# A per-image 7x7 convolution on TensorE: fp16 halves on the whole array, or fp32 on 32x32 tiles of it

## The chip, the cores and the metric

The kernel runs on one core of a Trainium2 chip. The metric is the device time of one execution in microseconds (us), lower being better. TensorE (PE) multiplies; PEld is its weight load, which overlaps PE. VectorE (DVE), ScalarE (ACT) and GpSimd (POOL) do the elementwise work. SyncE (SP) issues the transfers between HBM and SBUF; 16 DMA engines carry them out.

## The reference

x has 4 images of 384 channels of 128x128 pixels, in fp32. Layer 0 adds an attention block over channels to x; the change leaves its arithmetic alone. Layer 1 is what changes:

```python
x_avg = x.mean(axis=(2, 3)); x_max = x.max(axis=(2, 3))
x_w = jax.nn.gelu(x_avg @ w_avg.T + b_avg + x_max @ w_max.T + b_max, approximate=False)
xr = (x_w[:, :, None] * w_mix[None, :, :]).reshape(b, c, 7, 7)
Gx = jnp.sqrt(jnp.sum(xr * xr, axis=(2, 3), keepdims=True))
kern = gamma[None] * (xr * (Gx / (Gx.mean(axis=1, keepdims=True) + EPS))) + beta[None]
out = conv 7x7 of each (image, channel) with its own kern          # pad 3, x -> x + out
...
x = x + _L1_conv_ref(_gn(x), ...)                                  # _gn: group norm, 32 groups
```

The 7x7 weights of one channel are, in every image, the same `w_mix` times a number of that image and channel, plus `beta` in all 49 places. So the convolution of an image is a scaled `w_mix` convolution plus `beta` times a 7x7 box sum.

## The kernel before, in words

Layer 0 runs image by image and writes x + block(x) to `x1_dram` in HBM. Once the last image is through (`batch_done`), layer 1 does three things.

**Tables.** Group norm of layer 1, the gate (`gate_ready`, Gelu) and the scale of each channel and image are worked out in small steps on all engines. The tables are then spread to all partitions through PE (`d4`, `chb`, L1187 and L905). After that `wfold`, the 7x7 weights as two fp16 halves, is spread in 42 rounds: two matmuls on PE (L1196), and a copy out of PSUM by ACT in the even rounds (L910) and by DVE in the odd ones (L1528).

**The loop over channels.** For each of 384 channels ACT makes the normed image twice: `zfull`, scaled for the `w_mix` part (L926), and `ypad` for the box part (L930), 4 instructions each, one for each image; then `zhi`, the fp16 of `zfull` (L933). DVE expands the channel's weights into banded matrices `toep` (L1555), takes the rest `zlo` (L1560), and makes the 7-wide sums along a row (L1562 to L1568). PE multiplies the 128 rows of the image by the bands: 14 matmuls of `zhi` with both halves of the weights (L1211), 7 of `zlo` (L1214), and one fp32 matmul of the box sums (L1217), each with 512 columns (4 images of 128 pixels). DVE scales the result and adds x1 (L1546).

**Transfers.** SP loads `xg`, four channels at a time, with one transfer for each image (L578), and stores `og` in the same form (L589). Each has 128 rows on 128 partitions, with 4 pieces of 512 bytes in a row.

Of the kernel before, what the change touches and what calls it, by code (L numbers as in the profile page):

```python
# [7 lines left out]
F32 = mybir.dt.float32  # L8
# [5 lines left out]
P = 128  # L14
B, C, H, W = 4, 384, 128, 128
HW = H * W
# [52 lines left out]
FOLD = -(-P // K7)  # L69
BAND = FOLD * K7  # L70
CG = 4
NCG = C // CG
XP = W + 2 * PAD
MIN_W = 1e-30
MIN_S = 1e-12
W_TOP = 1024.0
S_TOP = 64.0
assert S_TOP * (GN_SIZE * HW) ** 0.5 < 65504
# [8 lines left out]
def build(nc, x, w_qkv, dw_qkv, chans, w_avg, w_max, w_mix_ch, w_mix_ky,  # L87
          ident_in, member_in, headmask_in, band_in, sel_in,
          to_row_in, from_row_in, out):
    ctx = ExitStack()  # L90
    with ctx:
# [7 lines left out]
        x1_dram = nc.dram_tensor("x1_scratch", (B, C, HW), F32, kind="Internal").ap()  # L99
# [48 lines left out]
        def carve(start, *dims):  # L148
            n = int(np.prod(dims))
            v = arena[:, start:start + n]  # L150
            names = "abcd"[:len(dims)]
            if len(dims) > 1:
                v = v.rearrange(f"p ({' '.join(names)}) -> p {' '.join(names)}",
                                **{k: d for k, d in zip(names, dims)})
            return v, start + n

        def carve16(start, *dims):
            words = -(-int(np.prod(dims)) // 2)
            v = arena[:, start:start + words].bitcast(F16)[:, 0:int(np.prod(dims))]
            names = "abcd"[:len(dims)]  # L160
# [55 lines left out]
        wfold, o = carve16(o, C, 2 * K7, K7)  # L216
        chb, o = carve(o, 4, C, B)

        sig, o = carve(o, C)
        band, o = carve(o, BAND)  # L220
        band16, o = carve16(o, BAND)
        toep, o = carve16(o, 2, 2 * K7, BAND)
        o_tmp = o
        xg, o = carve(o, 2, B, CG, W)
        og, o = carve(o, 2, B, CG, W)
        ypad, o = carve(o, 2, B, XP)
        zfull, o = carve(o, 2, B, W)
        zhi, o = carve16(o, 2, B, XP)
        zlo, o = carve16(o, 2, B, XP)
        s2, o = carve(o, B, XP)  # L230
        s4, o = carve(o, B, XP)
        s6, o = carve(o, B, W)
        box, o = carve(o, 2, B, W)
# [4 lines left out]
        wT, o_l1 = carve(o_tmp, 2, G, C)  # L238
        selk, o_l1 = carve(o_l1, K7, P)
        wky, o_l1 = carve(o_l1, C * K7)  # L240
        selk16, o_l1 = carve16(o_l1, K7, P)
        wky16, o_l1 = carve16(o_l1, 2, C * K7)
        d4, o_l1 = carve(o_l1, 2, P, B)
        wmx, o_l1 = carve(o_l1, G, K7 * K7)
        wsq, o_l1 = carve(o_l1, G, K7 * K7)
        assert o_l1 <= o, o_l1
# [80 lines left out]
        wf_ready = sem("wf_ready")  # L327
        wf_even = sem("wf_even")
        wf_odd = sem("wf_odd")
        wky_hi = sem("wky_hi")  # L330
        wky_split = sem("wky_split")
        wdiv_ready = sem("wdiv_ready")
        wky_scaled = sem("wky_scaled")
        sig_ready = sem("sig_ready")
        sig_set = sem("sig_set")
# [13 lines left out]
        xg_in = [sem(f"xg_in{i}") for i in range(2)]  # L349
        zfull_ready = sem("zfull_ready")  # L350
        yz_ready = sem("yz_ready")
        zlo_ready = sem("zlo_ready")
        toep_ready = sem("toep_ready")
        box_step = sem("box_step")
        box_ready = sem("box_ready")
        conv_ready = sem("conv_ready")
        og_ready = sem("og_ready")
# [6 lines left out]
        x1r = x1_dram.rearrange("b (g p) n -> b p g n", p=P)  # L364
        x1y = x1_dram.rearrange("b c (y w) -> y b c w", w=W)
        outy = out.rearrange("b c y w -> y b c w")
# [33 lines left out]
        def wf_in(t):  # L400
            return ps[:, 2 * (t % 2):2 * (t % 2) + 2, 0:64 * K7].rearrange("p v (c k) -> p c v k", k=K7)

        def wf_out(t):
            r, q = t // 6, t % 6
            return wfold[:, 64 * q:64 * (q + 1), :, r].rearrange("p c (v k) -> p c v k", v=2)
# [14 lines left out]
        def _(sp):  # L420
# [148 lines left out]
            for dst, src in ((wT[:, 0], w_avg), (wT[:, 1], w_max), (wmx, w_mix_ch), (band, band_in)):  # L569
                sp.dma_start(dst, src).then_inc(l1_in, 16)  # L570
            sp.dma_start(selk[0:K7], sel_in).then_inc(l1_in, 16)
            sp.dma_start(wky[0:K7], w_mix_ky).then_inc(l1_in, 16)

            sp.wait_ge(l1_ready, 2)

            def load_x1(s, cols):
                for b in range(B):
                    sp.dma_start(xg[:, s, b], x1y[:, b, cols, :]).then_inc(xg_in[s], 16)  # L578

            for s in range(2):  # L580
                load_x1(s, slice(s * CG, (s + 1) * CG))

            def groups(k, last):
                for s in range(2):

                    sp.wait_ge(og_ready, k * (2 * CG) + CG * (s + 1) + 2)
                    sp.sem_inc(passed, 1)
                    for b in range(B):
                        sp.dma_start(outy[:, b, bass.ds(k * (2 * CG) + s * CG, CG), :], og[:, s, b]).then_inc(og_stored[s], 16)  # L589
                    if not last:  # L590
                        load_x1(s, bass.ds(k * (2 * CG) + (s + 2) * CG, CG))

            with sp.Fori(0, NCG // 2 - 1) as k:
                groups(k, False)
            groups(NCG // 2 - 1, True)
            for s in range(2):
                sp.wait_ge(og_stored[s], 16 * B * (NCG // 2 + 1))


        @block.gpsimd  # L600
        def _(pool):
# [61 lines left out]
            pool.wait_ge(l1_ready, 2)  # L663
            nc.gpsimd.memset(ypad, 0.0).then_inc(pads_zero, 1)
            nc.gpsimd.memset(zhi, 0.0).then_inc(pads_zero, 1)
            nc.gpsimd.memset(zlo, 0.0).then_inc(pads_zero, 1)
# [3 lines left out]
        def _(act):  # L670
# [215 lines left out]
            act.wait_ge(l1_in, 16 * 6)  # L886
# [4 lines left out]
            act.sem_inc(wf_even, 1)  # L891
            act.wait_ge(wky_scaled, 1)
            A(wky16[0:K7, 0], wky[0:K7], ACT.Copy).then_inc(wky_hi, 1)
# [6 lines left out]
            act.wait_ge(sig_ready, 1)  # L900
            A(sig, ps[:, 4, 0:C], ACT.Copy).then_inc(sig_set, 1)
            for t in range(4 * G):
# [5 lines left out]
            for t in range(0, 6 * K7, 2):  # L908
                act.wait_ge(wf_ready, t + 1)
                A(wf_out(t), wf_in(t), ACT.Copy).then_inc(wf_even, 1)  # L910
            act.wait_ge(chb_set, 4 * G + 2)
            act.wait_ge(wf_even, 3 * K7 + 1)
            act.sem_inc(l1_ready, 1)
            act.wait_ge(pads_zero, 3)
            with act.Fori(0, NCG // 2) as k:
                for s in range(2):
                    for c in range(CG):
                        K = k * (2 * CG) + (CG * s + c)
                        if c == 0:
                            act.wait_ge(xg_in[s], k * (16 * B) + 16 * B)  # L920

                        act.wait_ge(box_ready, K + 1)
                        act.wait_ge(conv_ready, K + 1)
                        act.sem_inc(passed, 1)
                        for b in range(B):
                            ins = A(zfull[:, c % 2, b], xg[:, s, b, c, :], ACT.Identity,  # L926
                                    bias=chb[:, 3, bass.ds(K, 1), b], scale=chb[:, 2, bass.ds(K, 1), b])
                        ins.then_inc(zfull_ready, 1)
                        for b in range(B):
                            A(ypad[:, c % 2, b, PAD:PAD + W], xg[:, s, b, c, :], ACT.Identity,  # L930
                              bias=chb[:, 1, bass.ds(K, 1), b], scale=chb[:, 0, bass.ds(K, 1), b])
                        act.wait_ge(zfull_ready, K + 1)
                        A(zhi[:, c % 2, :, PAD:PAD + W], zfull[:, c % 2], ACT.Copy).then_inc(yz_ready, 1)  # L933
# [3 lines left out]
        def _(pe):  # L937
# [227 lines left out]
            pe.wait_ge(l1_in, 16 * 6)  # L1165
            pe.wait_ge(batch_done, B)

            pe.wait_ge(diag_ready, B + 1)
            mm(ps[:, 0, 0:C], ones[:], diag[:].rearrange("p g c -> p (g c)"), start=True, stop=True).then_inc(wdiv_ready, 1)
# [12 lines left out]
            pe.wait_ge(diag_ready, B + 2)  # L1182
            mm(ps[:, 4, 0:C], ones[:], diag[:].rearrange("p g c -> p (g c)"), start=True, stop=True).then_inc(sig_ready, 1)
            for t in range(4 * G):
# [5 lines left out]
            pe.wait_ge(wky_split, 1)  # L1190
            for t in range(6 * K7):
                r, q = t // 6, t % 6

                pe.wait_ge(wf_odd if t % 2 else wf_even, t // 2 + 1)
# [446 lines left out]
```

## Time and profile before

| | us |
|---|---|
| median of 3 runs | 8895.66 (8894.32 to 8899.72) |
| the profiled execution | 8909.9 |
| its span, from the first instruction to the last | 8908.1 |
| layer 0, up to the first step of layer 1 | 6666.9 |
| from there to the first matmul of the loop over channels (42.1 + 97.8 + 10.8) | 150.7 |
| the loop over channels (6817.6 to 8899.6) | 2082.0 |
| its end, with the last stores | 8.5 |

The times of the table's lower rows are the borders of stretches of the profiled execution, in us from the start of its span. A row of the profile with "xN" stands for N instructions; an fp32 matmul leaves two records. "Granted clock" is the share of full speed that TensorE was allowed.

### The profile page before, as it was taken

To read this page: it belongs to the slowest core of one execution; us is meant where nothing else is said; L and a number is where in the kernel's file an instruction comes from. 1 tells how busy PE (TensorE), PEld (TensorE's weight loads), DVE (VectorE), ACT (ScalarE), POOL (GpSimd) and SP (SyncE) were. 2 spreads that over 40 slices of the span, in tenths; PEclk is the share of its full clock that TensorE was granted. 3 is DMA by queue.
4 is the path that set the end of the run, shared out by engine and by line. 5 is a ranking of instruction groups with operands and counts; after the bars stand their busy time and mean duration, and the time that the engine had idled before them with its cause. 6 is when DMAs were issued, how large, how long until landed. Compare 5 with 4: busy or idle time off the path is not lost.

```text
span 8908.1 us, 125207 instructions
## 1 busy us (share of the span) xinstructions
PE 7843.2 (88%) x35840; PEld 4082.0 (46%) x35840; DVE 7938.0 (89%) x8369; ACT 5643.3 (63%) x9499; POOL 3928.6 (44%) x1549
## 2 busy tenths in 40 slices
PE   4888888888988797888879888888886999999999
PEld 2444544445554443554444445455442444444444
DVE  5999997889999797999988799999787999999999
ACT  2777774367777544777763477777436666666666
POOL 3888880078888305888860288888100000000000
PEclk7999998899999898999989899999897999999999
DMA  3111106701111392111118501110451333333333
GB/s 153 41 43 43 43 29 222 250 38 43 38 40 43 115 310 79 39 40 43 43 58 266 177 38 43 43 40 36 153 201 38 94 100 98 94 95 101 96 94 94
DMA packets 656276, 813.56 MB, mean 91 GB/s; under 512 B 25038, under 2 KB 420302, under 8 KB 654293
## 3 DMA queue, kind: packets, MB, share of 16 engines
q1 hardware_dynamic: 655964, 810.11, 27.8%
q8 instruction: 109, 1.79, 0.1%
q14 instruction: 203, 1.66, 0.1%
HBM read 508.02 MB, written 301.99 MB: 91 GB/s over the span
## 4 chain that ended last, share of the span: by engine, by line
PE 40%; issue 25%; POOL 23%; ACT 7%; DVE 4%; POOLq 0%; ACTq 0%; DVEq 0%; DMA 0%; SPq 0%
PE ps L1211 13%; POOL arena L644 9%; POOL arena L638 7%; PE ps L989 7%; PE ps L1214 7%; PE ps L1217 4%; POOL arena L627 4%; PE ps L971 3%; PE ps L1115 3%; POOL arena L615 2%; ACT arena L750 2%; ACT arena L692 2%; ACT ps L739 1%; DVE ps L1306 1%; PE ps L1002 1%
## 5 line engine op out<-in xcount | busy, mean ns | idle before, releaser
L1306 DVE SCALAR_TENSOR_TENSOR ps<-arena,dw,ps 128x1024 f32<-128x1024 f32 (+1 forms) x3136 | 3818.3, 1274 | 461.9 <-ACT ps L739 438.8
L989 PE MATMUL ps<-arena 128*128 128x512 f32 x6912 | 3269.4, 615 | 270.3 <-POOL arena L615 257.1
L644 POOL TENSOR_TENSOR arena<-arena 128x1024 f32<-128x1024 f32 (+1 forms) x1024 | 2403.3, 2347 | 913.2 <-ACT arena L750 854.9
L989 PEld LDWEIGHTS ps<-arena 128*128 128x128 f32 x6912 | 1290.9, 197 | 1592.5 <-issue 1492.3
L1211 PE MATMUL ps<-arena 128*128 128x512 f16 x5376 | 1232.8, 380 | 14.5 <-ACT arena L933 14.5
L728 ACT ACTIVATE arena<-ps,bias_u 128x512 f32<-128x512 f32 x1152 | 783.4, 680 | 589.8 <-PE ps L989 583.8
L1115 PE MATMUL ps<-arena 128*128 128x512 f32 x2304 | 1053.4, 603 | 5.5 <-ACT arena L861 5.5
L926 ACT ACTIVATE arena<-arena 128x128 f32<-128x128 f32 x1536 | 633.6, 484 | 662.1 <-issue 649.7
L615 POOL TENSOR_TENSOR arena<-arena 128x1536 f32<-128x1536 f32 x128 | 439.8, 3437 | 1389.9 <-ACT arena L709 1389.9
L750 ACT ACTIVATE arena<-arena,dw 128x1024 f32<-128x1024 f32 (+1 forms) x768 | 872.6, 1137 | 173.1 <-POOL arena L644 173.1
L1211 PEld LDWEIGHTS ps<-arena 128*128 128x128 f16 x5376 | 521.9, 97 | 790.6 <-issue 221.8
L638 POOL TENSOR_SCALAR arena<-arena,dw 128x1024 f32<-128x1024 f32 (+1 forms) x256 | 723.5, 2826 | 26.3 <-POOL arena L644 26.3
L739 ACT ACTIVATE ps<-arena,dw 128x1024 f32<-128x1024 f32 (+1 forms) x448 | 497.4, 1110 | 250.1 <-DVE arena L1306 249.7
L1214 PE MATMUL ps<-arena 128*128 128x512 f16 x2688 | 645.9, 379 | 0.0
L1115 PEld LDWEIGHTS ps<-arena 128*128 128x128 f32 x2304 | 422.7, 192 | 471.8 <-issue 470.4
L930 ACT ACTIVATE arena<-arena 128x128 f32<-128x128 f32 x1536 | 627.6, 480 | 0.0
L1002 PEld LDWEIGHTS ps<-ident,arena 128*128 128x128 f32 x3048 | 382.7, 144 | 526.3 <-issue 374.9
L1002 PE MATMUL ps<-ident,arena 128*128 128x128 f32 x3048 | 475.3, 279 | 119.8 <-ACT arena L776 112.4
L971 PE MATMUL ps<-arena,to_row 128*32 128x128 f32 x6144 | 287.6, 371 | 329.2 <-ACT arena L692 329.2
L1306 DVE SCALAR_TENSOR_TENSOR arena<-arena,dw,ps 128x1024 f32<-128x1024 f32 (+1 forms) x448 | 566.9, 1265 | 0.4
L1009 PE MATMUL ps<-arena 128*128 128x144 f32 (+1 forms) x3072 | 517.2, 306 | 2.3 <-ACT arena L844 2.3
L876 ACT ACTIVATE std<-ps,eps_gn 128x128 f32<-128x128 f32 x128 | 47.1, 368 | 729.7 <-PE ps L1126 729.7
(178 smaller groups left out, 9314.6 us busy)
## 6 DMA issues: line engine op xcount, KB each, us to landing
arena<-in_x SPq DMA_DIRECT2D x224, 768.0 KB, 5.7
arena<-in_x SPq DMA_DIRECT2D x64, 1536.0 KB, 6.5
arena<-v_scratch SPq DMA_DIRECT2D x128, 768.0 KB, 6.5
x_scratch<-arena SPq DMA_DIRECT2D x128, 768.0 KB, 4.5
arena<-x_scratch SPq DMA_DIRECT2D x384, 256.0 KB, 4.2
out<-arena SPq DMA_DIRECT2D x384, 256.0 KB, 3.0
v_scratch<-arena SPq DMA_DIRECT2D x180, 512.0 KB, 2.6
arena<-in_x SPq DMA_DIRECT2D x12, 2048.0 KB, 7.2
```

What stands on the lines that cost most here:

```text
L638: nc.gpsimd.tensor_scalar(part, ubuf[:, m, r0 + dy:r1 + dy, dx:dx + W], dw[:, m, 3 * dy + dx:3 * dy + dx + 1], None, ALU.mult).then_inc(po ...
L644: nc.gpsimd.tensor_tensor(acc, acc, part, ALU.add).then_inc(pool_step, 1)
L728: A(ubuf[:, m, 2 + ROWS_T * j:2 + ROWS_T * (j + 1), 1:W + 1], ps[:, 4 + t % 2, :].rearrange("p (r w) -> p r w", w=W), ACT.Identity, bias=b ...
L750: A(prod[:, z % 2, r0 * W:r1 * W].rearrange("p (r w) -> p r w", w=W), ubuf[:, m, r0 + dy:r1 + dy, dx:dx + W], ACT.Copy, scale=dw[:, m, 3 * ...
L926: ins = A(zfull[:, c % 2, b], xg[:, s, b, c, :], ACT.Identity, bias=chb[:, 3, bass.ds(K, 1), b], scale=chb[:, 2, bass.ds(K, 1), b])
L930: A(ypad[:, c % 2, b, PAD:PAD + W], xg[:, s, b, c, :], ACT.Identity, bias=chb[:, 1, bass.ds(K, 1), b], scale=chb[:, 0, bass.ds(K, 1), b])
L989: ins = mm(ps[:, 4 + t % 2, :], wc[:, k, P * m:P * (m + 1)], xin[:, odd, k, TILE * j:TILE * (j + 1)], start=(k == 0), stop=(k == G - 1))
L1002: ins = pe.transpose(ps[:, 6, P * (x - xs[0]):P * (x - xs[0] + 1)], accs[:, odd, 2 * g + q, W * r:W * (r + 1)], ident[:])
L1115: ins = mm(ps[:, s + a, :], at[:, k, P * a:P * (a + 1)], vin[:, j, k], start=(k == 0), stop=(k == G - 1))
L1211: mm(res, toep[:, c % 2, plane, 0:P], zhi[:, c % 2, :, kx:kx + W], start=(plane == 0), stop=False)
L1214: mm(res, toep[:, c % 2, kx, 0:P], zlo[:, c % 2, :, kx:kx + W], start=False, stop=False)
L1306: V.scalar_tensor_tensor(out=dst if last else acc, in0=ubuf[:, m, r0 + dy:r1 + dy, dx:dx + W], scalar=dw[:, m, 3 * dy + dx:3 * dy + dx + 1 ...
```

## The change

Layer 1's convolution is cut otherwise. The 128 rows of an image are cut into four strips of 26 output rows (`OUT_Y`) that read 32 input rows (`WIN_Y`), with 24 rows left over. One unit is four channels (c) by four strips (r), so 16 matmuls whose weights are 32x26, each on a 32x32 tile of the array of its own: the strip chooses the rows of the array, the channel its columns. Four such units and a fifth, with the 24 rows left over of all 16 channels, make a supergroup (`SG` = 16 channels, `UNITS` = 5); there are 24.

In a unit ACT makes only `y`, the normed strips (16 instructions). PE runs 7 matmuls of 512 columns for each of the 16 tiles for the `w_mix` part, all in fp32, into PSUM banks 0 to 3, and four more into banks 4 to 7: `pick`, which passes x1 through, and three box parts, of `y` and of the sums of 2 and of 4 neighbours that GpSimd makes (`s2`, `s4`). DVE scales the first part into `og` and adds the second.

The banded matrices come ready from HBM (`toep`), since they no longer hold a scale, so `wfold` and its spreading go. `x1_dram` now has the images of a channel side by side. SP issues for each unit 4 loads (one for each strip) and 16 stores (one for each channel and image), and for each supergroup 4 loads of `toep`. The first strip begins three rows above the image, so its load has 29 rows; the loads of the rows left over have 27.

```diff
+WIN_Y = 32
+OUT_Y = WIN_Y - K7 + 1
+NY = P // WIN_Y
+LAST_Y = NY * OUT_Y
+LAST_WIN = H - LAST_Y + PAD
+SG = CG * NY
+NSG = C // SG
+UNITS = NY + 1
...
-        x1_dram = nc.dram_tensor("x1_scratch", (B, C, HW), F32, kind="Internal").ap()
+        x1_dram = nc.dram_tensor("x1_scratch", (C, B, HW), F32, kind="Internal").ap()
...
+        x1y = x1_dram.rearrange("c b (y w) -> y (c b) w", w=W)
...
+            def load_toep(m, par):
+                for r in range(NY):
+                    sp.dma_start(toep[WIN_Y * r:WIN_Y * (r + 1), par].rearrange("p q c k j -> p q (c k j)"),
+                                 toep_in[bass.ds(m * NY, NY)].rearrange("q i n -> i q n")).then_inc(toep_in_sem[par], 16)
+
+            def load_window(m, k):
+                for r in range(NY):
+                    if k < NY:
+                        lo, n, first = max(0, PAD - OUT_Y * r), WIN_Y, m * SG + CG * k
+                        row = OUT_Y * r - PAD + lo
+                    else:
+                        lo, n, first = 0, LAST_WIN, m * SG + CG * r
+                        row = LAST_Y - PAD
+                    sp.dma_start(xw[WIN_Y * r + lo:WIN_Y * r + n, k], x1y[row:row + n - lo, bass.ds(first * B, CG * B)]
+                                 ).then_inc(xw_in[k], 16)
+
+            def store(m, k, s):
+                for c in range(CG):
+                    for b in range(B):
+                        if k < NY:
+                            n = OUT_Y
...
+                        sp.dma_start(dst, og[WIN_Y * c:WIN_Y * c + n, s, :, b, :]).then_inc(og_stored[s], 16)
+
+            load_toep(0, 0)
+            sp.wait_ge(pads_zero, 1)
+            for k in range(UNITS):
+                load_window(0, k)
+
+            def units(m, par, half, last):
...
+                for k in range(UNITS):
+                    if not last:
+
+                        sp.wait_ge(rest_done, m * UNITS + (k + 3))
+                        sp.sem_inc(passed, 1)
+                        load_window(m + 1, k)
+                    sp.wait_ge(summed, m * UNITS + (k + 2))
+                    sp.sem_inc(passed, 1)
+                    store(m, k, (par * UNITS + k) % 2)
...
+                    nc.gpsimd.tensor_tensor(flat[1][:, 0:n - 1], flat[0][:, 0:n - 1], flat[0][:, 1:n], ALU.add).then_inc(pair_ready, 1)
+                    pool.wait_ge(pair_ready, m * UNITS + (k + 1))
+                    pool.sem_inc(passed, 1)
+                    nc.gpsimd.tensor_tensor(flat[2][:, 0:n - 3], flat[1][:, 0:n - 3], flat[1][:, 2:n - 1], ALU.add).then_inc(quad_ready, 1)
...
+            def accumulate(bank, weights, moving, start, stop):
+                for r in range(NY):
                     for c in range(CG):
...
+                        ins = mm(ps[WIN_Y * c:WIN_Y * c + OUT_Y, bank + r, :].rearrange("p (b w) -> p b w", b=B),
+                                 weights(r, c), moving(r, c), start=start, stop=stop)
...
+                    dve.wait_ge(conv_done, m * UNITS + (k + 1))
+                    dve.wait_ge(og_stored[s], half * (16 * SG * UNITS) + 16 * SG * ((par * UNITS + k) // 2 + 1))
+                    dve.sem_inc(passed, 1)
+                    V.tensor_tensor(og[:, s], conv, gain, ALU.mult).then_inc(scaled, 1)
+                    dve.wait_ge(rest_done, m * UNITS + (k + 3))
+                    dve.wait_ge(scaled, m * UNITS + (k + 2))
+                    dve.sem_inc(passed, 1)
+                    V.tensor_tensor(og[:, s], og[:, s], rest, ALU.add).then_inc(summed, 1)
```

On SP's queue, this stood in the loop over channels where the loads for one group of four channels end and the stores of the next begin (`out_0` is the output, `x1_scratch` is `x1_dram`; a shape is rows x pieces x elements):

```order
L578 ISA
L578 DMA arena<-x1_scratch 128x4x128
L586 REGISTER_ALU
L589 ISA [waits og_ready]
L589 DMA out_0<-arena 128x4x128
```

The rows now at the same place begin with the last store of a unit. Behind it come the four loads for the unit five units ahead, and the first of the next 16 stores:

```order
L583 DMA out_0<-arena 26x4x128
L599 REGISTER_ALU
L571 ISA [waits rest_done]
L571 DMA arena<-x1_scratch 29x16x128
L571 ISA
L571 DMA arena<-x1_scratch 32x16x128
L571 ISA
L571 DMA arena<-x1_scratch 32x16x128
L571 ISA
L571 DMA arena<-x1_scratch 32x16x128
L583 ISA [waits summed]
L583 DMA out_0<-arena 26x4x128
```

Four stores and four loads of 128 rows for four channels have become 16 stores of 26 rows and four loads of 29 and 32 rows. The loads now stand ahead of the unit's stores; before, they followed them.

On PE, one channel of the loop before was this:

```order
L1211 MATMUL ps<-arena 128x512 [waits og_ready,toep_ready,yz_ready]
L1211 MATMUL ps<-arena 128x512 x13
L1214 MATMUL ps<-arena 128x512 [waits zlo_ready]
L1214 MATMUL ps<-arena 128x512 x6
L1216 REGISTER_ALU
L1217 MATMUL ps<-arena 128x512 [waits box_ready]
```

One unit of the loop now is this (26x512 is 26 output rows by 512 columns):

```order
L1208 MATMUL ps<-arena 26x512 [waits yw_ready,scaled]
L1208 MATMUL ps<-arena 26x512 x111
L1208 MATMUL ps<-arena 26x512 [waits summed]
L1208 MATMUL ps<-arena 26x512 x15
L1208 MATMUL ps<-arena 26x512 [waits boxw_ready]
L1208 MATMUL ps<-arena 26x512 x15
L1208 MATMUL ps<-arena 26x512 [waits pair_ready]
L1208 MATMUL ps<-arena 26x512 x15
L1208 MATMUL ps<-arena 26x512 [waits quad_ready]
L1208 MATMUL ps<-arena 26x512 x15
```

The 22 matmuls of a channel have become 176 of a unit, and those on the box sums now wait for GpSimd's two sums one after the other.

## Rows read from the trace of the kernel before

**Rows 1.** The head of the profile page.

```profile
span 8908.1 us, 125207 instructions
```

**Rows 2.** Stretches: length; busy PE, PEld, DVE, ACT, POOL; granted clock; DMA share; GB/s.

```profile
6666.90:6709.00 42.10, 29.40 (x89) 18.60 (x90) 21.79 (x57) 14.05 (x24) 0.00 (x0) 0.62 0.10 34
6709.00:6806.80 97.80, 34.18 (x84) 5.50 (x83) 76.03 (x21) 76.80 (x22) 0.00 (x0) 0.52 0.00 0
...
6817.60:8899.60 2082.00, 2081.94 (x8826) 926.33 (x8827) 2010.29 (x2686) 1423.02 (x3448) 0.00 (x0) 1.00 0.35 95
```

**Rows 3.** Timeline of one channel: start, duration, engine, line, operation, out<-in, count.

```profile
6836.07 3.21 PE L1211 MATMUL ps<-arena 128*128 128x512 f16 x14
...
6836.53 1.65 ACT L926 ACTIVATE arena<-arena 128x128 f32<-128x128 f32 x4 [1.71 <-issue]
...
6840.63 1.02 PE L1217 MATMUL ps<-arena 128*128 128x512 f32 x2
...
6841.49 3.20 PE L1211 MATMUL ps<-arena 128*128 128x512 f16 x14
```

**Rows 4.** Timeline of layer 0, PE alone: fp32 matmuls with 128 and 32 output columns.

```profile
173.34 2.83 PE L971 MATMUL ps<-arena,to_row 128*32 128x128 f32 x96 [1.26 <-ACT arena L692]
...
5902.51 7.89 PE L989 MATMUL ps<-arena 128*128 128x512 f32 x18
...
5910.67 0.59 PE L989 MATMUL ps<-arena 128*128 128x512 f32 x1
```

**Rows 5.** Instruction groups of GpSimd, forms apart: count, busy us, mean ns, idle before.

```profile
L644 POOL TENSOR_TENSOR arena<-arena 128x1024 f32<-128x1024 f32 x960 | 2269.5, 2364 | 851.3 <-ACT arena L750 796.3
L615 POOL TENSOR_TENSOR arena<-arena 128x1536 f32<-128x1536 f32 x128 | 439.8, 3437 | 1389.9 <-ACT arena L709 1389.9
L608 POOL MEMSET arena<- 128x11700 f32 x1 | 9.8, 9847 | 0.0
```

**Rows 6.** Timeline of layer 0, DVE: one input from PSUM, 1536 elements.

```profile
6516.02 1.75 DVE L1425 TENSOR_TENSOR arena<-arena,ps 128x1536 f32<-128x1536 f32 x1 [1.41 <-PE ps L1135]
```

**Rows 7.** Timeline of SP's queue: 8 loads at the start, then one group's stores and loads.

```profile
6807.08 5.45 SPq L578 DMA_DIRECT2D arena<-x_scratch  x8
...
6844.66 2.34 SPq L589 DMA_DIRECT2D out<-arena  x4
...
6847.20 2.88 SPq L578 DMA_DIRECT2D arena<-x_scratch  x4
```

**Rows 8.** The store's line: durations in ns (min/median/max), then us to landing.

```profile
L589 SPq DMA_DIRECT2D out<-arena x384: 372/407/760, 6844.7 to 8904.1; - x192
L589 SPq FUSED_REGOPS  x376: 37/37/51, 6844.5 to 8863.0; - x188
...
DMA to landing us min/median/max: 2.3/3.0/3.9
```

**Rows 9.** DMA from 6807 to 6817 us: busy tenths in 40 slices, packets, share.

```profile
DMA  0000144999998799999999999999999998421000
...
DMA packets 4224, 2.10 MB, mean 210 GB/s; under 512 B 128, under 2 KB 4224, under 8 KB 4224
...
q1 hardware_dynamic: 4224, 2.10, 78.5%
```

**Rows 10.** DMA from 7000 to 8800 us.

```profile
DMA packets 350717, 174.17 MB, mean 97 GB/s; under 512 B 10631, under 2 KB 350717, under 8 KB 350717
...
q1 hardware_dynamic: 350717, 174.17, 35.2%
```

**Rows 11.** DMA from 6667 to 6680 us: packets, and two of the six transfers.

```profile
DMA packets 604, 1.42 MB, mean 110 GB/s; under 512 B 78, under 2 KB 334, under 8 KB 597
...
arena<-in_w_mix_ky SPq DMA_DIRECT2D x1, 73.5 KB
...
arena<-in_sel SPq DMA_DIRECT2D x1, 24.5 KB
```

**Rows 12.** What SP's queue waited for, 1450 to 1850 us: us, times, longest.

```profile
SPq L551 <- DMA x_scratch<-arena: 24.6, 26, 1.5
```

More of the change, by code:

```diff
@@ L398, in rows_turned_by, with supergroups @@
             return [r for r in range(rows_of(i)[0], RB) if (6 * r + 5) // 4 == k]
[L400 to L405, printed above, removed]
+        def supergroups(eng, body, ahead=False):
+            with eng.Fori(0, NSG // 2 - ahead) as k:
+                for par in range(2):
+                    body(k * 2 + par, par, k, False)
+            if ahead:
+                for par in range(2):
+                    body(NSG - 2 + par, par, NSG // 2 - 1, par == 1)
         pooled = (l1v[:, 0], l1v[:, 1])
@@ L600, in _ @@
+            supergroups(sp, units, True)
+            for s in range(2):
+                sp.wait_ge(og_stored[s], 16 * SG * (NSG * UNITS // 2 + 1))
         @block.gpsimd
@@ L936, in _ @@
+            supergroups(act, units)
         @block.tensor
@@ L1180, in _ @@
             ins.then_inc(gxm_ready, 1)
-            pe.wait_ge(diag_ready, B + 2)
-            mm(ps[:, 4, 0:C], ones[:], diag[:].rearrange("p g c -> p (g c)"), start=True, stop=True).then_inc(sig_ready, 1)
-            for t in range(4 * G):
+            for t in range(3 * G):
                 pe.wait_ge(d4_ready, t + 1)
@@ L1220, in _ @@
+            supergroups(pe, units)
         @block.vector
@@ new lines, in _ @@
+            dve.wait_ge(chb_set, 3 * G + 2)
+            for r in range(NY):
+                rows = slice(WIN_Y * r, WIN_Y * (r + 1))
+                for v in range(2):
+                    V.tensor_copy(chl[rows, v], chb[rows, v].rearrange("p (m r c) b -> p m r c b", r=NY, c=CG)[:, :, r])
+                ins = V.tensor_copy(so[rows], chb[rows, 2].rearrange("p (q c) b -> p q c b", c=CG)[:, :, r])
+            then(ins)
+            V.tensor_scalar(chl[:, 1], chl[:, 1], inside[:, 0:1], None, ALU.mult)
@@ new lines, in units @@
+            def units(m, par, half, last):
+                for k in range(UNITS):
+                    s = (par * UNITS + k) % 2
+                    if k < NY:
+                        gain = so[:, bass.ds(m * NY + k, 1)].unsqueeze(3).broadcast_to([P, NY, B, W])
+                    else:
+                        gain = so[:, bass.ds(m * NY, NY)].unsqueeze(3).broadcast_to([P, NY, B, W])
+                    conv, rest = (ps[:, bank:bank + NY, :].rearrange("p r (b w) -> p r b w", b=B) for bank in (0, NY))
+                    dve.wait_ge(conv_done, m * UNITS + (k + 1))
[6 more added lines that the diff above has]
+                    V.tensor_tensor(og[:, s], og[:, s], rest, ALU.add).then_inc(summed, 1)
+                    if k == 0 and not last:
+                        box_weights(m + 1, 1 - par)
```

365 lines of the change are left out of this document (131 added, 234 removed).

## The prediction

> **What bounds the kernel now.** I read busy time by stretch first. Layer 1 begins at 6666.9 us. Its small steps take 42 us, and the 42 rounds that spread `wfold` take 98, with TensorE at half its clock (0.52 granted) and ACT and DVE copying in turn [rows 2]. Then comes the loop over channels: 2082 us, PE busy for all of it at full clock, DMA only 35% [rows 2]. The timeline of one channel shows how: 14 fp16 matmuls, later one in fp32, and the next channel starts 5.42 us after the last, 6841.49 - 6836.07 [rows 3]. 384 channels at 5.42 are the 2081 us. PE alone sets this loop; all that waits there waits for PE. So the change is worth what PE saves, unless something else becomes slower than 5.42 us for a channel, or 21.7 us for a unit of four.
>
> **PE now.** An fp32 matmul of 512 columns leaves two records. 18 such records take 7.89 us and one alone 0.59, so they follow one another by (7.89 - 0.59) / 17 = 0.43 us, and a matmul takes 0.86 [rows 4]. A unit has 176: 151 us one after the other, 9.4 us if 16 tiles run at once. Layer 0 already uses four tiles side by side: 48 fp32 matmuls of 128 columns, each on 32 columns of the array, take 2.83 us, where 48 x 0.86 / 4 = 10.3 would be needed one by one [rows 4]. So four column tiles with different data run at once; no row has tiles on different rows of the array. From below a unit takes 9.4 us, from above, if only the columns count, 151 / 4 = 38. The 96 records in 2.83 us also bound the issue: 29.5 ns for a record, 352 records in a unit, 10.4 us [rows 4]. I take 10.4: a strip has its own partitions, its own moving data and its own PSUM bank, as a column tile has its own columns.
>
> The Trainium skill ("TensorE: Matmul & The Clock Gate", Part 3) has 16 such tiles 10.6 times as fast as one after the other. By that a unit would take 151 / 10.6 = 14 us, an estimate, still less than the 21.7 of before; this trace shows only the four.
>
> **The other engines, for a unit.** ACT needs 1.65 us for 4 instructions of this size [rows 3]; 16 make 6.6 us at most. GpSimd's sums of 2144 elements: (3437 - 2364) / 512 = 2.1 ns for an element, so 3437 + 608 x 2.1 = 4.7 us each, 9.4 for both [rows 5]. DVE has two instructions of 2048 elements from PSUM, 1.75 x 2048 / 1536 = 2.3 us each [rows 6]. All lie beside one another, with `y` double-buffered, so none passes 10.4.
>
> **SP and the DMA engines.** SP issued a load or store in 0.37 to 0.41 us with about 0.1 of address work ahead of it [rows 8]; four stores filled 6847.20 - 6844.66 = 2.54 us, 0.63 each, some of it waiting [rows 7]. So 0.49 to 0.63; I take 0.55. 16 stores are 8.8 us, and 4 loads at 0.6 are 2.4. With 0.2 for waits, SP alone comes to 11.4 us for a unit.
>
> That holds if each transfer is spread over the 16 DMA engines, and this is where I think it fails. A transfer ends with one small packet on each engine that carried it. The 8 loads of 128 rows left 128 packets under 512 B, 16 each [rows 9]. The six small loads at 6667 us left 78: four have 128 rows, two (`in_sel` and `in_w_mix_ky`) have 7, and 4 x 16 + 2 x 7 = 78 [rows 11]. So a transfer of 7 rows runs on 7 engines: rows are dealt out, equally many to each. 32 rows go on 16 engines, 26 on 13, 24 on 12, 27 on 9. But 29 has no divisor from 2 to 16. If equal shares are a must, the load of 29 rows, 464 packets of 512 B, runs on one engine. The trace shows no count that tells equal shares from nearly equal ones (15 engines); I take equal, because both counts that it has are.
>
> The Trainium skill ("DMA: Bandwidth & Descriptors", "Why a DMA increments its semaphore by 16 and not by 1") says that it is the largest number up to 16 that divides the slowest dimension of both sides, and that 127 partitions land on one engine. The trace agrees at 128 and at 7. By that rule the sum is the one below; by nearly equal shares it would be that of the first rival.
>
> A packet of 512 B occupies an engine for 0.352 x 16 x 1800 / 350717 = 28.9 ns in the loop [rows 10] and 0.785 x 16 x 10 / 4224 = 29.7 ns in the burst [rows 9]; I take 29. How far may SP run ahead of an engine? The 8 loads put 256 packets on each engine and were issued in 5.45 us; data began 1.1 us in, so some 150 packets were done and about 105 waiting, and the last loads of that burst took longer to issue [rows 7, 9]. I take 100 (60 to 130): beyond that SP stands.
>
> A unit on SP, for four of five:
> - the 29-row load: 1.1 us to start, then 364 packets until 100 are left, 10.6: 11.7
> - three 32-row loads, 32 packets each behind the 100: 96 x 29 ns = 2.8
> - 16 stores: 8.8; engine 0 has 100 + 16 x 8 packets left in them, 6.6 us, so it runs dry
> - waits 0.2
>
> That is 23.5 us, more than PE's 10.4 and more than the 21.7 of before. The fifth unit has 4 loads on 9 engines (192 packets each, 3.0 beyond what runs ahead) and 16 stores: 12.0. The four loads of `toep` take 2.4. A supergroup takes 4 x 23.5 + 12.0 + 2.4 = 108.4 us.
>
> Behind SP's 29-row load stand the unit's 16 stores; DVE waits for them (`og_stored`) before it writes `og` again, PE for DVE (`scaled`), ACT for PE. All become idle together, and PE, busy less than half the time, may drop to half clock as it did at 0.52 [rows 2]: 20.8 us for a unit, still under 23.5.
>
> **What else moves.** The 98 us of `wfold` go, and 11 us of loading x1 before the loop. The first tables come at 6709 or a little sooner; the 12 small copies that are added lie beside the loads. SP issues tables and `toep` until about 6673 and waits for the memset of `xw`, 10240 x 9847 / 11700 = 8.6 us from 6667 [rows 5], so its five first windows run from 6675.5 for 4 x 14.5 + 3 = 61 us, to 6737. ACT starts sooner, but SP can't store before. The new order of `x1_dram` changes where 128 stores of layer 0 land, not their size; priced at nothing, since the wait for a landed store was 24.6 us in 26 times in the busiest stretch, 0.9 each [rows 12]. A us more for each would cost 128.
>
> **Sum.** 6737 + 23 x 108.4 + 58 (the last supergroup without loads, 5 units at 11.5) + 3.0 for the last stores to land [rows 8] = 9291, against a span of 8908.1 [rows 1]. The profiled execution took 1.8 us more than its span and lies 14.2 above the median of the runs, so the median would be 9291 + 1.8 - 14.2, about 9280 (+4.3%). Its own range: stores at 0.49 or 0.63, 130 or 60 packets ahead, 28.9 or 29.7 ns give 21.6 to 26.3 us for a unit, 99.8 to 120.7 for a supergroup, so 9080 to 9570.
>
> **The rivals.**
> - *The load of 29 rows is spread* (15 engines, or 16). Then SP's 11.4 us and PE's 10.4 are the pace: a supergroup takes 5 x 11.6 + 2.4 = 60.4, the loop starts at 6726, and 6726 + 24 x 60.4 - 12 = 8164 (-8.2%). For it: nothing in the trace shows 29 rows. Against: the counts. The point from which it decides: with 6737 + 23 x S + 61 = 8908 the supergroup S is 91.7 us, so it is faster wherever a unit of the first four takes less than (91.7 - 14.4) / 4 = 19.3.
> - *One engine is the bound, but SP is not held*, because the queue is deeper than the burst shows. Engine 0 carries 4 x (464 + 96) + 192 + 5 x 128 = 3072 packets in a supergroup, 89 us, and 3 for `toep`: 6737 + 23 x 92 + 58 + 3 - 12 = 8902 (+0.1%). Against: the issue time that grew within the burst.
> - *Strips don't run at once.* A unit then takes 38 us on PE, 120 units 4560, and the whole about 11,260. For it: only column tiles are shown.
>
> **Chances.** My forecast 0.76; spread 0.12; deep queue 0.07, half of it on either side; strips 0.05. The runs differ by 0.06%, and 0.2% is about what can be told from no change. So faster 0.155, same 0.02, slower 0.825. From 8880 to 9580 lie nearly all of the forecast's chance and over half of the deep queue's, 0.8 together.
>
> **What would show it.** Right: in the loop PE is busy about half the time (more if its clock falls), DMA share falls below 0.35 while the loop is longer, the line of the 29-row load takes some 11 us to issue while others take 0.4 to 1, small packets number one for such a load, and the chain of waits runs through SP and DMA. PE's 16 tiles start in bursts with 0.43 us between. Wrong: the 29-row load is issued in 0.5 us and leaves 15 or 16 small packets; or PE stays busy throughout with matmuls of one strip after those of another.

## The result, and the profile after

The changed kernel takes 9464.4 us (median of 4 runs, 9460.31 to 9471.18); the kernel before took 8895.0 beside it. The ratio is 1.0641, with a 95% interval from 1.0622 to 1.0659. Forecast were 9280 us (+4.3%) and a range of 8880 to 9580: direction and mechanism held, and the time lies 184 us above the forecast.

The head of the page after, and four groups of its instructions (count, busy us, mean ns, idle before and what ended it):

```profile
span 9458.4 us, 189445 instructions
...
L1208 PE MATMUL ps<-arena 32*26 32x512 f32 x42240 | 1632.3, 677 | 1126.4 <-issue 953.5
...
L944 ACT ACTIVATE arena<-arena 128x128 f32<-128x128 f32 x1920 | 752.6, 480 | 1989.5 <-PE ps L1208 1957.7
...
L1549 DVE TENSOR_TENSOR arena<-ps,arena 128x2048 f32<-128x2048 f32 x120 | 275.0, 2292 | 2116.0 <-DMA out<-arena 2048.3
L686 POOL TENSOR_TENSOR arena<-arena 128x2143 f32<-128x2143 f32 x120 | 450.9, 3758 | 1848.9 <-ACT arena L944 1848.9
```

Every engine but PE idles for more of the loop than it works. The stretches, with the columns of [rows 2]: the loop, then its last part, in which nothing is loaded any more:

```profile
6739.10:9400.00 2660.90, 1548.34 (x39784) 954.01 (x39776) 566.51 (x249) 720.76 (x1840) 858.72 (x229) 0.78 0.41 94
9400.00:9458.40 58.40, 46.98 (x1408) 35.75 (x1408) 20.88 (x10) 12.56 (x32) 21.05 (x6) 0.91 0.38 99
```

PE was busy for all of the 2082 us of the loop before [rows 2]; now for 1548 of 2661, 58%. Who holds all up is seen in SP's queue. Its timeline for one supergroup, as in [rows 7] (L560 loads `toep`, L571 the windows, L583 stores):

```profile
8019.02 2.42 SPq L560 DMA_DIRECT2D arena<-in_toep  x4
8021.80 17.79 SPq L571 DMA_DIRECT2D arena<-x_scratch  x4
8039.83 9.77 SPq L583 DMA_DIRECT2D out<-arena  x16
8049.95 13.33 SPq L571 DMA_DIRECT2D arena<-x_scratch  x4
8063.53 10.08 SPq L583 DMA_DIRECT2D out<-arena  x16
8073.97 13.69 SPq L571 DMA_DIRECT2D arena<-x_scratch  x4
8087.90 8.85 SPq L583 DMA_DIRECT2D out<-arena  x16
8097.10 13.65 SPq L571 DMA_DIRECT2D arena<-x_scratch  x4
8111.01 10.43 SPq L583 DMA_DIRECT2D out<-arena  x16
8121.76 2.57 SPq L571 DMA_DIRECT2D arena<-x_scratch  x4
8124.58 8.62 SPq L583 DMA_DIRECT2D out<-arena  x16
8136.26 1.77 SPq L560 DMA_DIRECT2D arena<-in_toep  x4
```

SP never pauses for long. Four loads that begin with one of 29 rows take 13.3 to 13.7 us to issue, and 17.79 behind the loads of `toep`; the four of 27 rows take 2.57. The line of the four loads at 8049.95 (shortest, median, longest issue in ns):

```profile
L571 SPq DMA_DIRECT2D arena<-x_scratch x4: 253/1010/10508, 8050.0 to 8062.3; - x4
```

One issue of the four takes 10.5 us. In order of time it is the second: the 29-row load itself went out in 0.25 us, and the load behind it was held. So it was for all 92 such pairs in the loop: 0.25 us for the 29-row load each time, and 10.3 us or longer for the one behind it. What the DMA engines did meanwhile (busy tenths and GB/s in 40 slices from 8051.5 to 8060.5 us):

```profile
DMA  0000000000000400000000000000000000000030
GB/s 23 20 23 20 20 14 23 20 20 18 18 18 18 91 18 18 18 18 18 18 18 18 18 18 18 18 16 18 18 18 18 18 18 18 18 18 18 18 91 18
DMA packets 330, 0.20 MB, mean 22 GB/s; under 512 B 0, under 2 KB 328, under 8 KB 328
```

A flat 18 GB/s is 512 bytes in 28 ns, about the packet time of one engine in [rows 10]. 328 such packets in 9 us, one every 27 ns, and none of the small packets that end a transfer: one engine works and 15 have nothing. (The two peaks of 91 are the other 2 packets, blocks of instructions.) Who waited in the loop, and the shares of the chain that ended last, by line (columns as in [rows 12]):

```profile
DVE arena L1549 <- DMA out<-arena: 2040.4, 108, 44.2
ACT arena L944 <- PE ps L1208: 1937.2, 113, 38.7
POOL arena L686 <- ACT arena L944: 1775.8, 113, 37.2
...
PE ps L1208 <- issue: 944.9, 105, 18.4
```

```profile
by line: SPq L571 48.9%; SPq L583 29.1%; issue 13.5%; PE ps L1208 5.6%; SPq L560 1.7%; POOL arena L675 0.3%; DVE arena L1549 0.2%; SPq L599 0.1%; DMA out<-arena 0.1%; DVE arena L1553 0.1%; SPq L600 0.1%; SPq L603 0.1%; SPq L385 0.0%; SPq L5
```

DVE waits for stores, PE for DVE, ACT for PE, POOL for ACT, and all of it for SP, whose loads and stores are 78% of the chain. The profile puts most of PE's idle time down to `issue`, as if it had waited for nothing, but the times show the wait. PE began 0.1 us after the end of the DVE instruction that sets `scaled`:

```profile
8051.12 2.29 DVE L1549 TENSOR_TENSOR arena<-ps,arena 128x2048 f32<-128x2048 f32 x1 [24.42 <-DMA out<-arena]
8053.51 14.35 PE L1208 MATMUL ps<-arena 32*26 32x512 f32 x352 [13.08 <-issue]
```

Of PE's 422 us of stops between 7000 and 8000, 410 end in this way, with an increment of `scaled`.

### The profile page after: what moved, and what is told of

It reads as the page before. It is cut to its first block, busy times and chain, and to the rows that moved or that the text cites. A ratio compares the mean times of both kernels' runs of the same rounds, so it can differ in the third digit from the quotient of the medians.

```text
span 9458.4 us, 189445 instructions
## 1 busy us (share of the span) xinstructions
PE 7341.2 (78%) x69154; PEld 4153.7 (44%) x69154; DVE 6439.2 (68%) x5908; ACT 4886.8 (52%) x7937; POOL 4839.0 (51%) x1788
## 4 chain that ended last, share of the span: by engine, by line
issue 32%; SPq 24%; POOL 22%; PE 13%; ACT 6%; DVE 4%; POOLq 0%; ACTq 0%; DVEq 0%; DMA 0%
SPq L571 14%; POOL arena L655 9%; SPq L583 9%; POOL arena L649 7%; PE ps L1003 6%; POOL arena L638 3%; PE ps L985 3%; POOL arena L626 2%; ACT arena L775 2%; PE ps L1208 2%; ACT arena L717 2%; ACT ps L764 1%; DVE ps L1331 1%; PE ps L1016 1%; PE ps L1023 1%
## 5 line engine op out<-in xcount | busy, mean ns | idle before, releaser
L1208 PE MATMUL ps<-arena 32*26 32x512 f32 x42240 | 1632.3, 677 | 1126.4 <-issue 953.5
L944 ACT ACTIVATE arena<-arena 128x128 f32<-128x128 f32 x1920 | 752.6, 480 | 1989.5 <-PE ps L1208 1957.7
L1208 PEld LDWEIGHTS ps<-arena 32*26 32x26 f32 x42240 | 1014.1, 104 | 1744.4 <-issue 1504.7
L1549 DVE TENSOR_TENSOR arena<-ps,arena 128x2048 f32<-128x2048 f32 x120 | 275.0, 2292 | 2116.0 <-DMA out<-arena 2048.3
L686 POOL TENSOR_TENSOR arena<-arena 128x2143 f32<-128x2143 f32 x120 | 450.9, 3758 | 1848.9 <-ACT arena L944 1848.9
L717 ACT ACTIVATE arena<-arena,cur 128x1024 f32<-128x1024 f32 x384 | 471.0, 1231 | 35.3 <-DVE cur L1337 35.3
```

Of the source, the lines that this page charges most:

```text
L944: ins = A(y[:, s, B * c + b, PAD:PAD + W], xw[:, k, B * c + b, :], ACT.Identity, bias=bias, scale=scale)
L1208: ins = mm(ps[WIN_Y * c:WIN_Y * c + OUT_Y, bank + r, :].rearrange("p (b w) -> p b w", b=B), weights(r, c), moving(r, c), start=start, stop ...
```

## The experiments

My theory was that of the prediction: the 29-row load keeps one DMA engine, and SP, which issues in order, stands behind it. The rivals: SP's 20 issues a unit are the pace anyway; PE's tiles are; the place of the rows matters, not their number. A time without an interval is that of a single run.

**The cause taken away, twice.** `e1_32rows` loads 32 rows for strip 0 and multiplies the three above the image by zero (two of the 96 loads, outside the loop, keep 29); `e2_16and13` brings the 29 rows by two DMAs.

```diff
+        x1p = x1_all[0:C * B * HW].rearrange("(c y w) -> y c w", y=H, w=W)
...
+                    if lo and not (isinstance(m, int) and k == 0):
+                        sp.dma_start(xw[0:WIN_Y, k], x1p[0:WIN_Y, bass.ds(first * B, CG * B)]).then_inc(xw_in[k], 16)
+                        continue
...
+            V.memset(chb[0:PAD, 0], 0.0)
```

> The load of strip 0 brings 32 rows in place of 29: three rows that lie ahead of the image in x1_scratch come along and are multiplied by a scale and bias of zero. Number of loads and stores unchanged. My theory (the 29-row load runs on one DMA engine and SP, which issues in order, stands behind it): four loads go out in about 2.5 us as the 27-row ones do in the changed kernel's timeline, 16 stores in 8.9 to 10.1, so a unit takes about 12.2 us, a supergroup 63.5 in place of 116.4, the time about 8230 us (8150 to 8350). Rival 1 (20 issues a unit on SP, or the small stores, set the pace by themselves): the time stays above 9300. Rival 2 (PE's tiles are the pace once loads are quick, at the 14.35 us that a unit's matmuls took in the loop of the changed kernel): about 8480, PE busy throughout.

```diff
-                    sp.dma_start(xw[WIN_Y * r + lo:WIN_Y * r + n, k], x1y[row:row + n - lo, bass.ds(first * B, CG * B)]
+                    for a, e in ((lo, lo + 16), (lo + 16, n)) if lo else ((0, n),):
+                        sp.dma_start(xw[WIN_Y * r + a:WIN_Y * r + e, k], x1y[row + a - lo:row + e - lo, bass.ds(first * B, CG * B)]
```

> The 29 rows are loaded by two DMAs, of 16 and of 13 rows; same rows, one issue more in four of five units. My theory: both spread (16 and 13 small packets), nothing is held, each unit takes 0.5 us more on SP than with 32 rows: about 8275 us (8190 to 8390). Rival 1 (SP's issues set the pace): slower than the changed kernel, 9464 + 4 x 0.5 x 24 = about 9510. If what matters is not the count of rows but the place they come from (the halo of strip 0), nothing changes: 9464 to 9510.

Measured: 8439.0 us with 32 rows (ratio to the kernel before 0.9485, 0.9469 to 0.9501) and 8529.2 in two parts (0.9583, 0.9567 to 0.9599). Three rows more that nobody needs save 1025 us of 9464, and the same 29 rows from the same place, brought in two parts, save 935: it is their number that counts, and not their place. SP's timeline with 32 rows (L574 is the load of strip 0, L576 the other three):

```profile
7744.56 0.34 SPq L574 DMA_DIRECT2D arena<-x_scratch  x1
7745.09 2.13 SPq L576 DMA_DIRECT2D arena<-x_scratch  x3
7747.48 7.83 SPq L588 DMA_DIRECT2D out<-arena  x16
```

Four loads now take 2.7 us. But both times lie 210 to 250 us above what I expected: a supergroup takes 72.4 us in place of 63.5 (7000.8 to 7724.3 for ten). The second rival holds in part: PE is the pace then. `e7_interleaved` to `e10_stores_alone` follow this up.

**The dose.** `e3_23rows` and `e4_25rows` load fewer rows for strip 0 (the second has 25 in the same place):

```diff
+                        if r == 0:
+                            n = lo + 23
```

> Strip 0 loads 23 rows in place of 29; its last six rows are left out of the computation. 23 has no divisor from 2 to 16. My theory: still one engine, 368 packets in place of 464, so 96 x 29 ns = 2.8 us less in each of four units: a supergroup of about 105, the time about 9200 us (9100 to 9300), one small packet for such a load. Rival (rows are dealt out nearly equally, and 29 was held for another reason): about 8230, with 12 to 16 small packets for it.

> Strip 0 loads 25 rows in place of 29; its last four rows are left out of the computation. 25 has the divisor 5. My theory: five engines with 80 packets each, 2.3 us, of which 1 to 2 us hold SP: a unit of about 13.5, the time about 8370 us (8200 to 8500), five small packets for such a load; so faster by some 800 us than with 23 rows, though it moves more. Rival (the time goes by the bytes or rows of that load): slower than with 23 rows, between that run and 9464.

Measured: 9239.0 us with 23 rows, within what I expected, and 8564.4 with 25, which is 194 us above the 8370 that I expected, as the times with 32 rows and in two parts were. The load that brings less is slower by 675 us. SP's timeline with 23 rows, then with 25:

```profile
7715.38 11.34 SPq L573 DMA_DIRECT2D arena<-x_scratch  x4
...
7736.39 10.53 SPq L573 DMA_DIRECT2D arena<-x_scratch  x4
```

```profile
7725.40 7.37 SPq L573 DMA_DIRECT2D arena<-x_scratch  x4
...
7743.29 2.91 SPq L573 DMA_DIRECT2D arena<-x_scratch  x4
```

23 rows hold SP for 2.7 us less than 29, as 96 packets fewer should (2.8). How many engines a load uses can be counted. Each of these answers spans ten supergroups, so 40 loads of strip 0 with 29, 23, 25, 32 and 16 + 13 rows, in this order (the packets under 512 B are the small ones that end a transfer):

```profile
DMA packets 197724, 109.66 MB, mean 94 GB/s; under 512 B 13200, under 2 KB 192394, under 8 KB 197514
```

```profile
DMA packets 193872, 107.69 MB, mean 100 GB/s; under 512 B 13199, under 2 KB 188542, under 8 KB 193662
```

```profile
DMA packets 195331, 108.37 MB, mean 136 GB/s; under 512 B 13360, under 2 KB 190000, under 8 KB 195120
```

```profile
DMA packets 200249, 110.63 MB, mean 153 GB/s; under 512 B 13800, under 2 KB 194920, under 8 KB 200040
...
q8 instruction: 149, 2.44, 1.6%
```

```profile
DMA packets 198850, 109.67 MB, mean 143 GB/s; under 512 B 14320, under 2 KB 193520, under 8 KB 198640
```

The other transfers of ten supergroups end in 640 x 13 + 160 x 12 + 160 x 16 + 40 x 9 = 13,160 small packets (stores of 26 and 24 rows, loads of 32 rows and of `toep`, loads of 27 rows). What is left for one load of strip 0 is 40 / 40 = 1, 39 / 40 or about 1, 200 / 40 = 5, 640 / 40 = 16, and 1160 / 40 = 29 = 16 + 13. (The count hangs by a few packets on where the stretch is cut: with 23 rows 13,199, and 13,202 when it ends 0.1 us later.) So it is the largest divisor up to 16. The Trainium skill ("DMA: Bandwidth & Descriptors", "Why a DMA increments its semaphore by 16 and not by 1") gives this rule for the slowest dimension of both sides, and these totals come out by it for nine numbers of rows (27 on 9 engines, 24 on 12, 26 and 13 on 13, 32 and 16 on 16, 25 on 5, 29 and 23 on one).

**The first unit's extra.** `e5_no_toep` loads `toep` for the first two supergroups alone (`load_toep(m + 1, 1 - par)` taken out of the loop, `load_toep(1, 1)` put ahead of it).

> The changed kernel, with toep loaded for the first two supergroups alone and used over; later supergroups get weights of other channels, so that part of the computation is left out. My theory: behind the four loads of toep the first window loads of a supergroup took 17.8 us to issue in place of 13.3 to 13.7, because the 1.5 MB of toep go through the same DMA engines ahead of the 29 rows; so without them 4.4 us of that and 2.4 us of their own issue go in each of 23 supergroups: 9464 - 156 = about 9308 us (9280 to 9340). Rival (the first unit is long for another reason, such as its wait for the unit before): only the issue goes, 9464 - 55 = 9409.

Measured: 9303.8 us, where I expected 9308 and the rival 9409. The first four loads of a supergroup take 13.99 us, like the others; in the changed kernel they took 17.79:

```profile
7734.99 13.99 SPq L571 DMA_DIRECT2D arena<-x_scratch  x4
```

**Another issuer.** In `e6_from_act` ACT issues the 29-row loads.

```diff
+            def load_first(m, k):
+                act.dma_start(xw[PAD:WIN_Y, k], x1y[0:WIN_Y - PAD, bass.ds((m * SG + CG * k) * B, CG * B)]).then_inc(xw_in[k], 16)
...
+                    if k >= 2 and not last:
+                        load_first(m + 1, k - 2)
...
+                    act.wait_ge(rest_done, m * UNITS + (NY + 2))
+                    act.sem_inc(passed, 1)
+                    load_first(m + 1, NY - 1)
```

> The changed kernel, with the 29-row loads issued by ACT in the loop, each as soon as its buffer is free; SP issues all the others as before. My theory (the load keeps one engine, and it held SP because SP issues in order): ACT isn't held, since its next load comes a unit later, and SP's queue is free, but the one engine has 3072 packets of 29 ns in a supergroup, 89 us, and toep's share, about 5: 6737 + 23 x 94 + 60 = about 8960 us (8850 to 9100), the engine busy throughout. Rival 1 (the transfer keeps all engines or every queue from going on, whoever issues it): 9400 to 9500. Rival 2 (only SP's order mattered and the engine's load doesn't): as with 32 rows, 8440 to 8540.

Measured: 8926.9 us, close to the 8960 for one engine as the bound. But one step of my reason was wrong: ACT is held. Its line for these loads, from 7000 to 8200 us (shortest, median, longest issue):

```profile
L934 ACTq DMA_DIRECT2D arena<-x_scratch x53: 217/16629/20837, 6983.8 to 8185.7; - x53
```

By that the one DMA engine is still behind with the last such load when the next one comes, and whoever issues it stands, SP or ACT; what the move to ACT gave is that SP's other loads and all stores went on meanwhile. A supergroup took 92.1 us (7022.8 to 7943.9 for ten) and the time is 0.3% above the kernel before; the prediction put the break-even at 91.7.

**What holds PE once the loads are quick.** `e7_interleaved` is the 32-row version with another order on SP; in `e8_four` the loops also have four supergroups in their bodies in place of two.

```diff
+                for k in range(UNITS):
+                    sp.wait_ge(summed, m * UNITS + (k + 2))
+                    sp.sem_inc(passed, 1)
+                    for c in range(CG):
+                        if not last:
+                            load_window(m + 1, k, [c])
+                            if k < NY and c == 2:
+                                load_toep(m + 1, 1 - par, [k])
+                        store(m, k, (par * UNITS + k) % 2, [c])
```

> The 32-row version, with SP's work of a unit in another order: one strip's window load, then four stores, four times; toep's four loads go one to each of the first four units. With 32 rows PE's weight loads stood still 103 times for more than 0.9 us, 257 us in all, with no semaphore to wait for, and not once in the last supergroup, which has no loads. My theory: PE's instructions are fetched by the same DMA engines and come late while a burst of loads fills them; spread out, the bursts are a quarter as long, and over half of the 257 us go, with some more for the clock that falls behind each stop: about 8270 us (8180 to 8340). Rival (the stops belong to the number of PE's instructions, not to the loads): 8439 within 30 us. PE without stops would take 11.3 us a unit, 32 ns a record: 120 units from 6700 on are 8060.

> The interleaved version, with four supergroups in the body of each loop in place of two: 5 branches back on PE in place of 11. In the 32-row run such a branch held PE for 5.5 us and the matmuls behind it for 2.9 more. My theory: 6 x 8.5 = 51 us less than the interleaved version, about 8220 us (8130 to 8300). Rival (instructions are fetched no faster in a straight run than behind a branch): no difference from the interleaved version.

Measured: 8365.0 us (0.9400, 0.9385 to 0.9416) and 8347.7 (0.9382, 0.9367 to 0.9398). Better than 8439, but by 74 where I expected 170, and by 17 more where I expected 51. A good part was given back in a new wait. One thing that PE waited for in `e8_four`, 7000 to 8200 us:

```profile
PE ps L1208 <- DMA arena<-in_toep: 105.8, 16, 9.7
```

`toep`'s last quarter, issued in the fourth unit, was late for the next supergroup. `e9_toep_early` issues it in the first two units:

```diff
-                            if k < NY and c == 2:
-                                load_toep(m + 1, 1 - par, [k])
+                            if k < 2 and c % 2:
+                                load_toep(m + 1, 1 - par, [2 * k + c // 2])
```

> As the run with four supergroups in a loop's body, but toep's four loads go out in the first two units, two in each, in place of one in each of four. In that run PE waited for toep's load at the start of a supergroup, 105.8 us in 16 supergroups from 7000 to 8200, since its last quarter was issued in the fourth unit while SP was a unit behind. My theory: that wait, which took back what the shorter bursts had given, goes: 6.6 us in each of 23 supergroups, 8348 - 150 = about 8200 us (8160 to 8270). Rival (PE would have stood still there anyway, for instructions or for ACT, which starts after the same event): 8320 to 8350.

Measured: 8279.1 us (0.9297, 0.9281 to 0.9312), the fastest version of this study, 7.0% less than the kernel before and 12.5% less than the changed one. The wait for `toep` is gone, but only 69 of the 150 us came: other stops of PE grew in its place (see the table below). `e10_stores_alone` is the 32-row version without a load in the loop:

> The 32-row version with SP's order of the changed kernel, without any load in the loop: the windows of the first supergroup and toep of the first two are used over, so the rest of the computation is left out; all stores stay. My theory (PE's instructions come late because of the loads' traffic): no stops of over 0.9 us without a semaphore but for those at branches, a unit of 352 records at 32 to 35 ns, 11.4 to 12.5 us, 11 branches at 8.5: 8160 to 8290 us. Rival (the stops belong to the number of instructions): as with the loads, 8410 to 8440.

Measured: 8156.5 us, just below the 8160 to 8290 that I expected. How long PE's weight loads stood still from 7000 to 8000 us in `e9_toep_early`, in the 32-row version and without loads (us, times, longest):

```profile
PEld ps L1208 <- issue: 249.4, 425, 5.4
```

```profile
PEld ps L1213 <- issue: 297.7, 369, 6.7
```

```profile
PEld ps L1208 <- issue: 75.8, 77, 4.6
```

As `issue` can hide a wait, here are the same stops (over 0.15 us) sorted by PE's own records: by the semaphore whose increment had just ended a wait of PE's, a branch, or neither.

| us of 7000 to 8000 | all | neither | branch | `toep` | `scaled` |
|---|---|---|---|---|---|
| 32 rows (`e1_32rows`) | 297.7 | 251.1 | 41.1 | 0 | 5.5 |
| `e7_interleaved` | 247.4 | 114.7 | 6.9 | 119.3 | 6.5 |
| `e8_four` | 251.2 | 141.3 | 0 | 108.0 | 1.9 |
| `e9_toep_early` | 249.4 | 192.2 | 15.9 | 0 | 41.3 |
| without loads (`e10_stores_alone`) | 75.8 | 42.5 | 33.3 | 0 | 0 |

(A stop with both a wait and a branch stands under the wait.) So the other order of the loads did cut the stops with neither by over half, and the wait for `toep` took that back. In `e9_toep_early` those stops grew again, and a new wait came for `scaled`, that is for DVE, which stood longer for the stores, as the first of these rows shows beside that of `e8_four`:

```profile
DVE arena L1550 <- DMA out<-arena: 316.4, 42, 11.4
```

```profile
DVE arena L1550 <- DMA out<-arena: 125.3, 19, 8.4
```

And the same millisecond in stretches, 32 rows and then without loads:

```profile
7000.00:8000.00 1000.00, 869.98 (x24251) 546.72 (x24233) 323.53 (x152) 436.91 (x1114) 521.48 (x139) 0.93 0.74 153
```

```profile
7000.00:8000.00 1000.00, 966.37 (x29463) 754.20 (x29444) 397.18 (x185) 525.69 (x1340) 628.23 (x168) 0.97 0.28 75
```

Without loads PE ran 29,463 records in place of 24,251 with the same program for PE and the same stores. So the stops belong to the loads and not to the number of instructions. Stores that come late because SP is busy with loads are not the reason: with 32 rows only 5.5 of the 297.7 us end with `scaled`. The packets in the trace point to the fetch of instructions. In that millisecond of the 32-row version PE has 71 stops of over 0.9 us, and 69 of them end 1.1 to 2.1 us after a block of 16 KB has come through the queue of instructions; by chance one in five would, since a block comes every 4.8 us. Why a block is late, and how it waits in a DMA engine, no row shows.

## Why the prediction came out as it did

**The mechanism was right**: one engine for 29 rows, SP held behind it, all others idle behind SP's stores. Counts, dose and both ways of taking it away agree. **Its place was one instruction off**: I wrote that the 29-row load would take some 11 us to issue. It takes 0.25, and the next load 10.5. For the sum that is the same. PE's tiles did start in steps at the head of a unit, but mostly 0.85 us apart and not 0.43, at the lower clock.

**The size.** A supergroup took 116.4 us (1163.8 for ten, 7087.2 to 8251.0) in place of 108.4. By the terms of the sum, with the mean of the 21 whole supergroups from 6800 to 9400 us in SP's timeline:

| a supergroup, us | forecast | measured |
|---|---|---|
| four loads of the first unit | 14.5 | 17.95 |
| four loads of units 2 to 4 | 43.5 | 40.9 |
| four loads of the fifth unit | 3.0 | 2.6 |
| 80 stores | 44.0 | 48.1 |
| `toep`, issue | 2.4 | 2.3 |
| waits and pauses | 1.0 | 4.6 |
| sum | 108.4 | 116.4 |

The term that failed in kind is `toep`: I priced its four issues and nothing behind them. Its 1.5 MB pass the engines ahead of the 29 rows and hold SP for 17.95 - 13.64 = 4.3 us more; without it 160.6 / 23 = 7.0 us went from a supergroup, 2.3 + 4.3 and a pause. The held loads elsewhere were 0.9 us shorter than forecast, 30 packets of 29 ns: by that SP ran some 130 packets ahead and not 100, an estimate that puts the whole difference there. The stores were too cheap at 0.55: 9.6 us for 16. Most take 0.31 us and the address work, but the first of each 16 took 1.24 us to issue in the median, and about one more of them was held. And pauses between SP's phases are 0.3 each, 1.6 at the end of a supergroup, not 0.2 a unit.

**The ends.** SP's first 20 loads ended at 6738.6, forecast 6736.5, but by two errors that cancel: they began 12 us sooner than I put the end of GpSimd's memset, and took 75.6 us in place of 61. The 23rd supergroup took 108 us on SP in place of the others' 116.4 and ended at 9407.8. The rest took 51 us in place of 61, since PE had by then run 1.6 units of the last supergroup. 6739 + 22 x 116.4 + 108 + 51 = 9459, the span within a us. So the sum was 167 us short of the span; the other 17 of the 184 are the step from the span to the median of the runs, for which I took 11 off and which was 6 up.

**The other engines.** PE did fall in its clock: 0.78 granted in the loop, so part of it at 1.2 GHz and part at 2.4. The unit that began at 8053.5, after a stop of 13 us, had 0.50 granted in its first 3.5 us (65 records) and 1.00 in its last 7 (209 records). It took 14.35 us of PE, not 10.4, but PE stood idle for 42% of the loop and it made no difference. DVE 2.29 and ACT 6.28 us came as said; GpSimd's sums took 3.76 each in place of 4.7. That the DMA share would fall below 0.35 was wrong: it is 0.41. The strips' common rows and `toep` add bytes, so that the rate stayed the same while the loop grew longer (94 GB/s for 2661 us against 95 for 2082), and `toep`'s packets of 2912 bytes, 221 ns each in the mean, alone make up 0.06 of the share.

**The rivals.** That the load is spread was priced at 8164 us; where it really is spread the kernel takes 8439. What I left out there: beside the loads PE's weight loads stand still, 251 us in 1000 with no wait and no branch. PE's own pace was sized nearly right: without loads a unit of 352 records takes 352 / 29463 x 1000 = 12.0 us at a clock of 0.97, where I had 10.4, so 16 tiles do run at once. The deep queue was priced at 8902; with the 29-row load off SP's queue the one engine as the bound gave 8927.

The Trainium skill ("TensorE: Matmul & The Clock Gate", Part 3) led to an estimate of 14 us a unit. The 12.0 of that run, its stops included, is less: here 16 tiles were 151 / 12.0 = 12.6 times as fast as one after the other.

## What to carry to other kernels

Look at the number of rows of every DMA: one that has no divisor from 2 to 16 ran on one engine here, and three useless rows more were worth 1025 us. A slow transfer is paid by what the same queue issues behind it, so read the issue time of the instruction after it, not its own. And when a bound is taken away, price what the bytes of the quick transfers then hold up, and look at PE's stops beside them too when it runs many small matmuls. And where a profile says that an engine waited for nothing, look at what ended just before it started.

## What the runs showed of the hardware that was not expected

- Beside 153 GB/s of traffic PE's weight loads stood still 251.1 us in 1000 with no wait and no branch, beside 75 GB/s 42.5. Instructions moved in blocks of 16 KB (149 in 2.44 MB), and 69 of 71 stops over 0.9 us ended 1.1 to 2.1 us after one had come. The Trainium skill ("Runtime: NRT & Kernel Launch", "Instruction fetch mechanics") says that such blocks are fetched while the current one runs, mostly hidden; the block size agrees, but by these stops the hiding didn't hold here. It also says that a taken branch breaks the fetch ahead when its target isn't at hand: in the trace of the 32-row version the 11 branches back in PE's loop took 60.2 us in all.
- An issue that is held blocks its engine, ACT as well as SP: 16.6 us in the median on ACT, 10.8 on SP for the load behind one of 29 rows.
